# Selective scans of 1024 columns over two quads, one PSUM bank for y, du in one product, and other passages between layers

### What does this kernel compute?

```python
def step(h, xs):                       # h: (batch, 256 channels, 16 states)
    d_t, B_t, C_t, u_t = xs
    dA = jnp.exp(d_t[..., None] * A)
    h = dA * h + (d_t * u_t)[..., None] * B_t[:, None, :]
    y = jnp.einsum('bdn,bn->bd', h, C_t)
    return (h, y)
...
y = jnp.swapaxes(ys, 0, 1) + u * D
y = y * jax.nn.silu(z)
return y @ W_out.T
...
x = x + _L0_conv_ref(_gn(x), ...)      # and so on for layers 1, 2 and 3
```

### Which lines change?

Two quads become one scan of 1024 columns. Their decays lie in two neighbouring PSUM banks, and column 0 of the second quad's decay is kept at zero, so that the scan's state does not run from one quad into the next. The second quad's starting state is added to its first drive value instead: GpSimd computes delta * A of the first columns (`lead`), ScalarE takes the exponential and, in `carry`, adds decay times state. There are now two pairs of decay banks where there were three single banks. Both halves share one bank of y, and skip, gate and some sums move to other steps. The product du is one of 1024 columns. The group normalisation ahead of layer 1 has fewer steps, and in layer 3 ScalarE writes the windows that VectorE wrote.

```diff
-X_BUFS, DA_BANKS, ZS_BUFS, U_BUFS = 5, 3, 3, 2
+X_BUFS, DA_PAIRS, ZS_BUFS, U_BUFS = 5, 2, 3, 2
+PAIR = 2
...
-    "skip0": -1, "skip1": 3, "gate0": 6, "gate1": 10, "project": 12, "stats": 15,
+    "skip0": 2, "skip1": 6, "gate0": 5, "gate1": 9, "project": 12, "stats": 15,
...
-    return q + 2 if on_pool(q) or held(q) else q + 1
+    return q + 2 if on_pool(q) or held(q) or q % GROUPS == 0 else q + 1
...
-        da_ps, c_ps, mid_ps, y_ps = bank[0:DA_BANKS], bank[3], bank[4:6], bank[6:8]
+        da_pair = [psum[:, PAIR * T * p:PAIR * T * (p + 1)] for p in range(DA_PAIRS)]
+        mid_both, mid_ps, c_ps, y_ps = psum[:, 4 * T:6 * T], bank[4:6], bank[6], bank[7]
...
             def save(q):
                 k = q % UNITS
-                act.wait_ge(S["scan_ready"], QUADS * (q + 1))
+                act.wait_ge(S["scan_ready"], PAIR * (q + 1))
...
-            def decay(i):
-                q, d = divmod(i, QUADS)
+            def decay(q, d):
...
-                if i >= DA_BANKS:
-                    act.wait_ge(S["scan_ready"], i - DA_BANKS + 1)
-                act.activation(da_ps[i % DA_BANKS][:, :], delta_rep[h][:, d, :], ACT.Exp,
+                if q:
+                    act.wait_ge(S["scan_ready"], PAIR * (q - 1) + e + 1)
+                act.activation(da_pair[e][:, T * second + second:T * (second + 1)], delta_rep[h][:, d, second:T], ACT.Exp,
                                scale=a_neg[:, QUADS * k + d:QUADS * k + d + 1]).then_inc(S["da_ready"], 1)
+
+
+            def carry(q):
+                t, k = divmod(q, UNITS)
+                h, g = divmod(k, GROUPS)
+                n = HALVES * (t - 1) + h + 1
+                if g == 0:
+                    act.wait_ge(S["lead_ready"], n)
+                    act.activation(lead_da[:, 8 * h:8 * h + 8], lead[:, 8 * h:8 * h + 8], ACT.Exp).then_inc(S["leadexp_ready"], 1)
+                    act.wait_ge(S["leadexp_ready"], n)
+                act.wait_ge(S["drive_ready"], q)
+                act.wait_ge(S["st_saved"], q - UNITS + 1)
+                for e in range(PAIR):
+                    d, at = PAIR * e + 1, 8 * h + PAIR * g + e
+                    first = chain[q % X_BUFS][:, d, 0:1]
+                    act.activation(first, state[:, QUADS * k + d:QUADS * k + d + 1], ACT.Identity,
+                                   scale=lead_da[:, at:at + 1], bias=first).then_inc(S["carry_ready"], 1)
...
-                if t is not None and n < HALVES:
-                    keep_delta(t, n)
-                if t == 0 and n == HALVES - 1:
+                if t is not None and 1 <= n <= HALVES:
+                    keep_delta(t, n - 1)
+                if t == 0 and n == HALVES:
...
                 for n in range(QUADS):
-                    i = QUADS * (w + 1) + DA_BANKS + n
-                    if 0 <= i < QUADS * NUNITS:
-                        decay(i)
+                    q = unit(w + 2)
+                    if q is not None:
+                        decay(q, n)
+                    if q is not None and n == QUADS - 1 and q >= UNITS:
+                        carry(q)
                     after_decay(w, n)
...
-            def scan(q, d):
+            def scan(q, e):
...
-                dve.wait_ge(S["da_ready"], i + 1)
-                if q and d == 0:
+                dve.wait_ge(S["da_ready"], QUADS * q + PAIR * (e + 1))
+                if q and e == 0:
                     dve.wait_ge(S["drive_ready"], q)
...
-                x = chain[q % X_BUFS][:, d, :]
-                dve.tensor_tensor_scan(x, da_ps[i % DA_BANKS][:, :], x,
-                                       state[:, QUADS * k + d:QUADS * k + d + 1],
+                if q >= UNITS:
+                    dve.wait_ge(S["carry_ready"], PAIR * (q - UNITS) + e + 1)
+                x = chain[q % X_BUFS][:, PAIR * e:PAIR * (e + 1), :].rearrange("p d t -> p (d t)")
+                dve.tensor_tensor_scan(x, da_pair[e], x, state[:, QUADS * k + PAIR * e:QUADS * k + PAIR * e + 1],
                                        ALU.mult, ALU.add).then_inc(S["scan_ready"], 1)
...
-                if q is not None and held(q) and d == 0:
+                if q is not None and held(q) and e == 0:
                     read_out(q)
                 q = unit(w)
-                if q is not None and not on_pool(q) and not held(q) and d == (2 if q % UNITS == 0 else 3):
+                if q is not None and not on_pool(q) and not held(q) and e == 1:
                     read_out(q)
 
             for w in steps():
-                for d in range(QUADS):
+                for e in range(PAIR):
                     q = unit(w + 1)
                     if q is not None:
-                        scan(q, d)
-                    after_scan(w, d)
+                        scan(q, e)
+                    after_scan(w, e)
...
-                if t + 3 < OWN:
-                    dve.wait_ge(S["v_ready3"], 3 * (t + 2))
-                    window(t + 3, 1 - p, "win3")
                 store_tile(t, p)
```

More of the change, by code:

```diff
@@ L200, in build @@
         tile_sums = sb("tile_sums", [C, 2, TILES])
+        flat_stats = stats[:, :, :].rearrange("p t s -> p (t s)")
+        lead, lead_da = flat_stats[:, 0:16], flat_stats[:, 16:32]
         def carve(tensor):
@@ L293, in build @@
         assert 3 * SIZE <= TAPS * T
-        bank = [ctx.enter_context(nc.psum_tensor(f"bank{k}", [C, T], F32)) for k in range(8)]
+        psum = ctx.enter_context(nc.psum_tensor("psum", [C, 8 * T], F32))
+        bank = [psum[:, T * k:T * (k + 1)] for k in range(8)]
         work0, work1 = bank[0], bank[1]
-        da_ps, c_ps, mid_ps, y_ps = bank[0:DA_BANKS], bank[3], bank[4:6], bank[6:8]
+        da_pair = [psum[:, PAIR * T * p:PAIR * T * (p + 1)] for p in range(DA_PAIRS)]
+        mid_both, mid_ps, c_ps, y_ps = psum[:, 4 * T:6 * T], bank[4:6], bank[6], bank[7]
         o_ps, spec_ps = bank[1], bank[6:8] + bank[4:6]
@@ L457, in group_norm @@
                 pe.wait_ge(S["mv_ready"], s)
+                if layer == 1:
+                    mm(work0[:, 0:2], groupmat, totals).then_inc(S["gmean_ps"], 1)
+                    return
                 mm(work0[:, 0:1], groupmat, mv[:, 0:1]).then_inc(S["gmean_ps"], 1)
@@ L473, in bcast_c @@
                 pe.wait_ge(S["dts_ready"], t + 1)
[L474 removed]
+                if q == NUNITS - 1:
+                    pe.wait_ge(S["du_ready"], HALVES * TILES)
+                elif vectored(q):
                     pe.wait_ge(S["prod_ready"], vectored(q))
[L476 removed]
+                mm((mid_ps[0] if q == NUNITS - 1 else c_ps)[:, :], c_sel[:, k % GROUPS, :], dts[t % 2]).then_inc(S["cbc_ready"], 1)
             def skip(t, h):
                 pe.wait_ge(S["u_ready"], HALVES * (t + 1))
[L481 to L483 removed]
+                if t or h:
+                    pe.wait_ge(S["gate_done"], HALVES * t + h)
+                mm(y_ps[:, :], w_skip[:, h, :], u[t % U_BUFS][:, h, :], stop=False).then_inc(S["skip_done"], 1)
             def sums(q):
@@ L489, in sums, with project @@
                     pe.wait_ge(S["pprod_ready"], pooled(q + 1))
-                else:
+                elif q < NUNITS - 1:
                     pe.wait_ge(S["prod_ready"], vectored(q + 1))
                 for d in range(QUADS):
-                    m = mm(y_ps[h][32 * d:32 * (d + 1), :], sum_sel[:, :], chain[q % X_BUFS][:, d, :],
+                    if q == NUNITS - 1:
+                        pe.wait_ge(S["last_prod"], d + 1)
+                    m = mm(y_ps[32 * d:32 * (d + 1), :], sum_sel[:, :], chain[q % X_BUFS][:, d, :],
                            start=False, stop=(n == GROUPS - 1))
                 m.then_inc(S["sums_done"], 1)
+            def project(t, h):
+                pe.wait_ge(S["gate_done"], HALVES * t + h + 1)
+                if h == 0:
+                    pe.wait_ge(S["du_ready"], HALVES * min(t + 3, TILES))
+                    mm(mid_ps[1][:, :], ident, px(t), stop=False)
+                m = mm(mid_ps[1][:, :], w_out[:, h, :], zs[t % ZS_BUFS][:, h, :], start=False, stop=(h == 1))
+                if h == 1:
+                    m.then_inc(S["proj_ready"], 1)
             def convolved(t, h):
@@ L515, in _ @@
                 q = unit(w)
-                if q and not on_pool(q):
+                if q and not on_pool(q) and q < NUNITS - 1:
                     bcast_c(q)
-                for q in (w - 2, w - 1):
-                    if unit(q) is not None and due(q) == w:
-                        sums(q)
+                if q == NUNITS - 2:
+                    bcast_c(q + 1)
+                t = tile_at(w, "dt")
+                if t is not None:
+                    pe.wait_ge(S["zs_ready"], HALVES * (t + 1))
+                    pe.wait_ge(S["dts_ready"], t + 1)
+                    for h in range(HALVES):
+                        mm(mid_ps[h][:, :], w_dt[:, h, :], dts[t % 2]).then_inc(S["dt_ready"], 1)
                 for h in range(HALVES):
@@ L524, in _ @@
                         skip(t, h)
+                for q in (w - 2, w - 1):
```

(97 more changed lines are left out.)

42 lines of the change are left out of this document (20 added, 22 removed).

### What did one profiled run look like?

How to read it: one execution, slowest core, us unless ns; L and a number is a source line. 1 busy time by engine, 2 the same in 40 slices (tenths; PEclk the granted TensorE clock), 3 DMA queues, 4 the chain that set the end, 5 groups by cost and what they waited for, 6 DMA issues and landing times.

```text
span 2401.7 us, 23916 instructions; the slowest of 8 cores (2386.5 to 2401.7 us)
## 1 busy us (share of the span) xinstructions
PE 1828.8 (76%) x6982; PEld 826.2 (34%) x6982; DVE 2240.4 (93%) x2231; ACT 1405.6 (59%) x2324; POOL 2041.6 (85%) x658
## 2 busy tenths in 40 slices
PE   4677887767777767777776776777569899799888
PEld 2222222222222222222222222222125555598777
DVE  4699999999999999999999999999969999799878
ACT  1666667776767777676777766676532222365422
POOL 1599998999999999999999999999949899666466
PEclk9677779888888888888888888898689999899899
DMA  5767766666777766777766777776610000000001
GB/s 165 121 113 105 105 118 112 99 101 113 120 107 121 115 97 102 124 111 108 125 106 98 108 125 108 112 124 99 105 42 0 1 0 1 1 14 13 12 27 45
DMA packets 121570, 205.31 MB, mean 85 GB/s; under 512 B 21728, under 2 KB 27104, under 8 KB 120544
## 3 DMA queue, kind: packets, MB, share of 16 engines
q1 hardware_dynamic: 120960, 203.18, 51.4%
q10 hardware_dynamic: 480, 0.60, 0.2%
HBM read 12.86 MB, written 4.19 MB: 7 GB/s over the span
## 4 chain that ended last, share of the span: by engine, by line
POOL 23%; PE 19%; DVE 18%; issue 15%; ACT 11%; SPq 9%; DMA 6%; ACTq 0%; POOLq 0%; DVEq 0%
PE bank L444 18%; POOL arena L1087 13%; SPq L371 8%; DVE arena L1272 5%; POOL over L1106 5%; DMA arena<-arena 5%; DVE v_part L1410 3%; ACT bank L778 3%; DVE arena L1280 3%; POOL over L1109 3%; POOL over L1112 1%; ACT L857 1%; ACT bank L860 1%; DVE arena L1420 1%; ACT arena L872 1%
## 5 line engine op out<-in xcount | busy, mean ns | idle before, releaser
L1272 DVE TENSOR_TENSOR_SCAN arena<-bank,state,arena 128x512 f32<-128x512 f32 x1024 | 1225.6, 1262 | 4.0 <-ACT bank L778 2.4
L1087 POOL TENSOR_TENSOR arena<-arena 128x2048 f32<-128x2048 f32 x254 | 1145.1, 4539 | 4.9 <-DMA arena<-arena 4.1
L778 ACT ACTIVATE bank<-arena,small 128x512 f32<-128x512 f32 x1024 | 699.4, 688 | 420.6 <-DVE arena L1272 416.2
L444 PE MATMUL bank<-arena,w_early 128*128 128x512 f32 x960 | 559.7, 709 | 60.7 <-ACT arena L835 33.6
L1097 POOL TENSOR_TENSOR arena<-arena 128x2048 f32<-128x2048 f32 x96 | 433.9, 4520 | 95.8 <-ACT state L764 94.1
L444 PE MATMUL bank<-arena,w_c 128*128 128x512 f32 x704 | 405.6, 713 | 121.6 <-DVE arena L1288 119.7
L444 PE MATMUL bank<-arena,small 128*32 128x512 f32 x2048 | 299.9, 682 | 205.9 <-DVE arena L1280 202.1
L1280 DVE TENSOR_TENSOR arena<-arena,bank 128x2048 f32<-128x2048 f32 x160 | 362.6, 2267 | 26.8 <-PE bank L444 26.8
L444 PEld LDWEIGHTS bank<-arena,w_early 128*128 128x128 f32 x960 | 200.6, 224 | 423.2 <-issue 385.0
L444 PEld LDWEIGHTS bank<-arena,w_c 128*128 128x128 f32 x704 | 157.6, 229 | 322.8 <-issue 168.9
L444 PE MATMUL bank<-v_part,w_hl 128*128 128x256 f32 x1728 | 224.0, 289 | 20.2 <-DVE v_part L1410 20.2
(11 more groups left out here) (144 smaller groups left out, 1893.2 us busy)
## 6 DMA issues: line engine op xcount, KB each, us to landing
arena<-arena SPq DMA_DIRECT2D x512, 256.0 KB, 4.7
arena<-arena SPq DMA_DIRECT2D x764, 64.0 KB, 4.0
xres<-in_x SPq DMA_DIRECT2D x7, 1024.0 KB, 16.0
out<-arena SPq DMA_DIRECT2D x16, 256.0 KB, 2.0
arena<-over SPq DMA_DIRECT2D x32, 64.0 KB
arena<-in_w SPq DMA_DIRECT2D x2, 576.0 KB, 5.8
xres<-in_x SPq DMA_DIRECT2D x2, 512.0 KB, 25.0
arena<-in_conv_rows SPq DMA_DIRECT2D x1, 512.0 KB, 25.5
```

The source lines that it names most:

```text
L444: return pe.matmul(dst, lhs, rhs, start=start, stop=stop)
L778: act.activation(da_ps[i % DA_BANKS][:, :], delta_rep[h][:, d, :], ACT.Exp, scale=a_neg[:, QUADS * k + d:QUADS * k + d + 1]).then_inc(S["d ...
L1087: pool.tensor_tensor(chain[q % X_BUFS], du_rep[h], b_sb[g].unsqueeze(1).broadcast_to([C, QUADS, T]), ALU.mult).then_inc(S["drive_ready"], 1)
L1272: dve.tensor_tensor_scan(x, da_ps[i % DA_BANKS][:, :], x, state[:, QUADS * k + d:QUADS * k + d + 1], ALU.mult, ALU.add).then_inc(S["scan_r ...
```

### What were the times without the change?

| | |
|---|---|
| time, median of 3 runs | 2392.49 us (2391.96 to 2392.53) |
| the profiled execution's own time | 2403.47 us |
| its span, slowest core | 2401.7 us (cores 2386.5 to 2401.7) |
| VectorE busy | 2240.4 us, 93% |
| GpSimd busy | 2041.6 us, 85% |
| TensorE matmuls busy | 1828.8 us, 76% |
| ScalarE busy | 1405.6 us, 59% |

### What was predicted before the run?

VectorE's scans and read-outs were taken to set the pace. From 2392 us, adding 270 for carry stalls net of the scan saving over 31 tiles and subtracting 8 for passages and windows gave about 2655; predicted 2650 us, range 2545 to 2740.

### Did it help?

New time over old: 1.134, so slower.

The changed kernel takes 2710.55 us (median of 4 runs, 2705.3 to 2724.12) against 2392.22 us (2391.46 to 2392.53): 318 us slower, ratio 1.134 (95% interval 1.131 to 1.137). The prediction said 2650 us, range 2545 to 2740.

What follows compares the result with a forecast made beforehand.

Steps and rivals of the forecast that it cites:

- VectorE sets the pace in layer 0 of the kernel before: Between 600 and 1400 us VectorE's scans take 589.0 us, read-outs 174.5, with only 7.2 us of waiting before either.
- Two scans joined save one fixed cost of 0.11 us: VectorE's scans: pairing removes one fixed cost per pair, 16 per tile, about 1.8 us of some 52.
- The stall per tile: VectorE waits for the carry between units: 8 to 12.7 us a tile, 10.5 taken, 8.7 net of the saving.
- A carry of about 0.2 us: ScalarE's carry, after two decays of 0.69 us, is part of a wait of roughly 1.8 us between units.
- Passages between layers and moved windows, 8 us together: Passages between layers and windows moved from VectorE to ScalarE save some 8 us in all.
- The sum, 2655 us: Whole kernel: 2392 + 270 - 8, about 2655 us, with the idle time before the scans, ended by ScalarE.
- The prediction's case against itself: ScalarE gets far enough ahead to hide the carry; shorter scans then count, about 2335 us; chance of faster 0.06.

### Why was the prediction right, and which terms were off?

The main cause: in six of the eight units of a tile the first scan waits for the carry, a small value that ScalarE computes only behind the unit's four decays, and the last two of those wait for the scan just before. VectorE, ScalarE and VectorE again work one after the other where they had overlapped. With the carry moved ahead of the last two decays and nothing else changed the kernel took 2504.7 us in place of 2710.6, 206 us less. With the carry left out but its wait kept at the same place it took 2631.4 us, and with the wait gone too 2440.3 us.

- **VectorE sets the pace in layer 0 of the kernel before, so that its waits are lost time: right.** It was busy for 793 us of the 800 between 600 and 1400 us. In the changed kernel it is idle for 362 us more in layer 0, and the last gate of the layer comes 323 us later.
- **Two scans joined save one fixed cost of 0.11 us: right, but not all of it was had.** Two scans of 1024 columns back to back last 4.58 us and one 2.34, so from one start to the next it is 2.24 us, against two of the old steps of 1.176 us, 2.35 together. Sixteen a tile are 1.8 us, 56 us over 31 tiles. VectorE's busy time in layer 0 fell by 41 us only (1653.5 to 1612.4). A scan that has another behind it gives way after 2.24 us, one that has a wait behind it lasts its whole 2.34. That a column costs about two product steps is seen from the product of 1024 columns, 1.20 us, beside the scan's 2.34. The Trainium skill says so too: in "DVE: opcode table, instruction layouts, handler registers and perf-mode slots", section "Datapath and trigger behaviour", the built-in scan runs at half throughput. The trace agrees.
- **The stall per tile, the time for which the scans wait for the carry: mechanism right, size a little low.** 10.5 us were taken, and the idle time is 379 / 31 = 12.2 us per tile. The eight waits were forecast as 1.4, 1.2, 0, 3.3, 2.3, 1.8, 0 and 2.7 us. A tile of the trace shows 0.3, 1.3, 0, 3.4, 2.3, 1.8, 0 and 2.5. These add up to 11.6 us. The single forecasts add up to 12.7; cutting them to 10.5 was the error. That they come so near is in part luck, as they were made with a carry of half its length.
- **A carry of about 0.2 us: wrong.** It was sized by the copy of four saved columns, 196 ns. The carry takes 375 ns; there are two of them, and a unit's first scan waits for the first. In "ScalarE: Activation LUTs", section "What ACT_TABLE_LOAD costs", the Trainium skill gives an ACTIVATE 186 ns plus 0.833 ns a column and about 93 ns for each operand that is a [128,1] pointer. The carry has two such operands, scale and bias, so an estimate from that page is 373 ns; the trace has 370 to 388.
- **Passages between layers and moved windows, 8 us together: near.** The passage to layer 1 is 5.5 us shorter and the rest of the kernel 0.7 us, so 6.2. The windows that went to ScalarE in layer 3 hardly show in the time.
- **The sum, 2655 us: 55 us low, and its errors partly cancel.** The stall was taken as 10.5 x 31 = 325 us and the idle time before the scans grew by 376 (2.9 to 378.9), which is 51 us more. The saving was 15 us too large. The other way go 16 us of read-out waits for TensorE (16.5 before, 0.8 after), which had not been counted. A later first scan, a longer wait of the last gate and the passages make up the other 5 or 6 us.
- **The prediction's case against itself, "the carry hides behind read-outs and gates, about 2335 us": the condition was not met, and its price was wrong as well.** Even with carry and wait left out the kernel took 2440.3 us, still slower than before. At that pace GpSimd's drives came too late for the scans (37 us; one scan at 1049.09 us began 0.09 us after its drive ended), and VectorE's products with C waited 62 us for TensorE, which ran the matmuls ahead of them at a lowered clock. Only with GpSimd's products halved too did it take 2356.1 us, ratio 0.982.

### What carries over to other kernels?

When a scan, or anything else on the engine that sets the pace, needs a small value from another engine, look at what stands ahead of that value in the other engine's program. If something there waits for the instruction just before the scan, the two engines take turns and every hand-over is paid in full; put the small value ahead of the work that waits, and see what else the value itself waits for: moved forward, the carry stood waiting for GpSimd's drive, and 206 of the 318 us came back. And before shortening the work of the engine that is 99% busy, here VectorE, look at the next one. GpSimd was busy for 758 of 800 us of layer 0. With the carry out of the way the kernel still took 2440.3 us, and 2356.1 once half of GpSimd's products with C were left out; only then did a saving of 56 us (512 scans at 0.11) begin to show.

### What did the runs show of the hardware that was not expected?

- A few columns on ScalarE don't all cost the same: a copy of 128x4 takes 196 ns, and an activation of 128x1 with scale and bias read from memory 375 ns.
- TensorE's clock makes one engine's delay another's. In the kernel without the carry TensorE idled 3.33 us before a burst and ran it at a granted clock of 0.63, six matmul instructions in 4.54 us; in the 12 us up to 1057 us, busy for 8.8 of them, its clock had been 1.00. With GpSimd relieved it idled 2.06 us and ran the same six at 1.00 in 2.84 us. Over the tiles the read-outs' wait for TensorE fell from 62 to 14 us, and the mean clock between 600 and 1400 us rose from 0.86 to 0.90. The Trainium skill, in "TensorE: Matmul & The Clock Gate", section "What's actually happening", has the throttled state as the default, released by activity; the trace agrees, with 0.63 behind the idle time and 1.00 behind the busy stretch.
- The wait follows the length of the burst. On core 5 of the kernel without the carry the read-outs wait 1.5 to 3.1 us behind the 24 bursts of 4.2 to 5.5 us and 0.5 to 0.8 behind the six of 2.84 us, so the lowered clock accounts for some 48 of the 63.5 us that they wait there.
- The length of the idle time ahead does not decide alone. With C spread ahead of the z products TensorE idled 2.34 us each time, and of 30 bursts 14 took 4.1 us or more and 16 took 2.8. In the changed kernel bursts behind 1.98 us took over 4.4 us. What decides between the two was not tested.
